# A sparse graph layer on one core: VectorE's picking of spill entries and ScalarE's use of them moved later in each tile

**Profile.** How to read it: one execution, slowest core, us unless ns; L and a number is a source line. 1 busy time by engine, 2 the same in 40 slices (tenths; PEclk the granted TensorE clock), 3 DMA queues, 4 the chain that set the end, 5 groups by cost and what they waited for, 6 DMA issues and landing times.

```text
span 1554.0 us, 14852 instructions
## 1 busy us (share of the span) xinstructions
PE 1027.5 (66%) x2900; PEld 515.3 (33%) x2932; DVE 1134.5 (73%) x2588; ACT 941.4 (61%) x1840; POOL 803.1 (52%) x807
## 2 busy tenths in 40 slices
PE   0007767877678677776778777668676677767914
PEld 0004333433334333343333333334333333333402
DVE  6688777787777877777777878877777778777443
ACT  5676565665657566675656657575765667565421
POOL 1016555655556555565555556655655555555603
PEclk9999888888888788888788889988988888888967
DMA  9999989888898888988899889988888898886511
GB/s 360 424 415 398 343 328 347 326 318 323 329 350 323 312 319 331 343 313 317 324 343 335 316 315 354 357 323 338 321 326 330 340 342 316 321 326 233 165 65 42
DMA packets 155471, 491.59 MB, mean 316 GB/s; under 512 B 27069, under 2 KB 27069, under 8 KB 151223
## 3 DMA queue, kind: packets, MB, share of 16 engines
q1 hardware_dynamic: 92672, 335.57, 56.5%
q0 software_dynamic: 62704, 155.02, 28.7%
HBM read 510.92 MB, written 33.82 MB: 351 GB/s over the span
## 4 chain that ended last, share of the span: by engine, by line
DVE 51%; another core or an unknown queue 21%; issue 15%; DMA 5%; ACT 4%; PE 2%; POOL 1%; DVEq 0%; ACTq 0%; POOLq 0%
DVE cand_word L644 18%; DVE folded L639 17%; DVE cand_index L648 6%; DMA h_scratch<-gathered_rows 3%; ACT gathered_rows L469 2%; ACT junk L482 1%; DVE entry L766 1%; PE acc L1043 1%; DVE own_entry L752 1%; DMA adj_tile<-in_adj_dram,bad_row_number 1%; DVE cand_sign L681 1%; DVE cand_index L660 1%; DVE left_word L671 1%; DVE cand_word L656 1%
## 5 line engine op out<-in xcount | busy, mean ns | idle before, releaser
L405 POOL DMA_INDIRECT gathered_rows<-h_scratch,slot_column x520 | 527.6, 1015 | 292.0 <-issue 156.9
L1043 PE MATMUL acc<-gathered_rows,diag 128*128 128x512 f32 x1040 | 540.1, 668 | 50.6 <-issue 21.1
L482 ACT ACTIVATE junk<-adj_tile,zero_unit 128x2048 bf16<-128x2048 f32 x256 | 510.8, 1995 | 4.0 <-DMA adj_tile<-in_adj_dram 4.0
L405 POOL DMA_INDIRECT gathered_rows<-h_scratch,spill_column x260 | 268.2, 1031 | 428.3 <-ACT spill_column L523 359.2
L1043 PEld LDWEIGHTS acc<-gathered_rows,diag 128*128 128x128 f32 x1040 | 232.4, 224 | 314.3 <-issue 312.6
L648 DVE FIND_INDEX8 cand_index<-cand_word,folded 128x8 uint32<-128x1024 f32 x256 | 311.5, 1217 | 0.0
L644 DVE MAX8 cand_word<-folded 128x8 f32<-128x1024 f32 x256 | 311.0, 1215 | 0.1
L639 DVE SCALAR_TENSOR_TENSOR folded<-adj_tile 128x1024 f32<-128x1024 f32 x256 | 310.4, 1213 | 0.0
L999 PE MATMUL poff<-spill_rank,lanes_before 128*128 128x1 f32 x128 | 34.4, 338 | 390.6 <-DVE spill_rank L688 385.5
L1051 PE MATMUL acc<-gathered_rows,spill_matrix 128*128 128x512 f32 x520 | 236.9, 599 | 7.2 <-issue 4.4
L752 DVE TENSOR_TENSOR own_entry<-pbrought,place_plus_one 128x96 f32<-128x96 f32 x64 | 16.4, 256 | 300.0 <-remote 266.2
(11 more groups left out here) (137 smaller groups left out, 685.4 us busy)
## 6 DMA issues: line engine op xcount, KB each, us to landing
adj_tile<-in_adj_dram SPq DMA_DIRECT2D x256, 1024.0 KB
gathered_rows<-in_x_dram SPq DMA_DIRECT2D x16, 1024.0 KB, 9.0
h_scratch<-gathered_rows SPq DMA_DIRECT2D x16, 1024.0 KB, 6.9
x_residual<-in_x_dram SPq DMA_DIRECT2D x64, 256.0 KB
out_dram<-out_tile SPq DMA_DIRECT2D x64, 256.0 KB
gathered_rows<-h_scratch,slot_column POOLq DMA_INDIRECT x520
gathered_rows<-h_scratch,spill_column POOLq DMA_INDIRECT x260
adj_tile<-in_adj_dram,bad_row_number POOLq DMA_INDIRECT x1, 12.8
```

The source lines that it names most:

```text
L405: nc.gpsimd.indirect_dma_start(out=into, out_offset=None, in_=h[:, :], in_offset=bass.IndirectOffsetOnAxis(ap=column, axis=0), bounds_chec ...
L482: nc.scalar.activation(junk[:, n % 2].rearrange("p (j c) -> p j c", j=2), both[:, :, half], ACT.Relu, bias=zero_unit[:], scale=-UP, accum_ ...
L1043: last = nc.tensor.matmul(acc[t % 2][:], diag[:, t % 2, s], slot(t % 2, s), start=False, stop=False)
```

**Timings so far.**

| what | before |
|---|---|
| median of 3 runs | 1558.02 us (1555.51 to 1566.85) |
| profiled execution, its own time | 1555.76 us |
| its span in the trace | 1554.0 us |
| busy: VectorE (DVE) | 1134.5 us, 73% |
| busy: TensorE matmul (PE) | 1027.5 us, 66% |
| busy: ScalarE (ACT) | 941.4 us, 61% |
| busy: GpSimd (POOL) | 803.1 us, 52% |
| mean DMA rate | 316 GB/s |
| chain that ended last | DVE 51%, unknown queue 21%, issue 15%, DMA 5% |

**Computes.**

```python
def layer(cur, incidence_m):
    head = (incidence_m > 0).astype(incidence_m.dtype)
    head = head / jnp.maximum(jnp.sqrt(jnp.sum(head * head, axis=-1, keepdims=True)), 1e-12)
    inc = incidence_m + head
    return (inc @ cur) / jnp.sum(inc, axis=-1, keepdims=True)

h = jnp.maximum(_layernorm(x, axis=-1), 0.0)
return x + layer(h, adj)
```

**Change tried.** VectorE's three steps of picking (find, take, sum) for tile t-2 move from the first round to the third: the first of them now stands behind the places of the second round and the own columns of tile t-1. ScalarE's spill columns and spill matrices of tile t-2 move from behind the first check to behind the third check and the owner copy of tile t-1.

```diff
@@ ScalarE @@
             for t in range(TILES + 2):
                 if t < TILES:
                     check(t, 0)
-                if t >= 2:
-                    spill_columns(t - 2)
-                    spill_matrix(t - 2)
                 if 1 <= t <= TILES:
                     roots(t - 1)
...
                     check(t, 2)
                 if 1 <= t <= TILES:
                     copy_owner(t - 1)
+                if t >= 2:
+                    spill_columns(t - 2)
+                    spill_matrix(t - 2)
                 if t < TILES:
                     check(t, 3)
@@ VectorE @@
                     low_words(p)
-                if pick:
-                    find_entry(q)
                 if scan:
                     find_values(t, 0)
                 if small:
                     values(p)
-                if pick:
-                    take_entry(q)
                 if scan:
                     find_places(t, 0)
                 if small:
                     counts(p)
-                if pick:
-                    sum_entry(q)
                 if scan:
                     fold(t, 1)
...
                     pay_columns(p)
+                if pick:
+                    find_entry(q)
                 if scan:
                     fold(t, 2)
                 if small:
                     heads(p)
+                if pick:
+                    take_entry(q)
                 if scan:
                     find_values(t, 2)
                 if small:
                     incs(p)
+                if pick:
+                    sum_entry(q)
                 if scan:
                     find_places(t, 2)
```

**Outcome.** The kernel now needs 9.3% more time.

The changed kernel took 1703.12 us (median of 10 runs, 1701.23 to 1705.84) against 1558.00 us for the kernel before; the ratio is 1.0925, with a 95% interval of 1.0901 to 1.0949. It is slower by about 145 us.

A forecast was written before the change was run, and what follows sets the result against it. The new round through ScalarE's spill columns was taken to bound the tile: 18.1 us plus 2.5 us for busy DMA, 20.6 us. That is 1.04 us less on 62 tiles, about 65 us less: 1493 us, between 1400 and 1585.

The forecast's parts named there:

- VectorE's wait of some 5 us ahead of the picking: VectorE, steady tile: the 5.26 us wait should go, as picking comes some 6.5 us later; alone allows 16.4 us a tile.
- The new round: Way from ScalarE's spill columns through GpSimd's gathers and TensorE to the owner copy, forecast at 20.6 us a tile.
- 11.2 us to the fourth own issue: GpSimd: spill columns, then four spill and four own gather issues, read before the change from 770.53 to 781.69.
- 4.8 us for the rest: TensorE and ScalarE: own products 3.67 us, search to copy 0.42 us, owner copy 0.69 us.
- The landing under load: Gathered rows' landing: 2.2 us with DMA quiet, 2.5 us added as an estimate for DMA engines 80 to 90% busy.
- The round's way goes by the own gathers alone: Round after the change: counted through spill and own gather issues, landing, own products, owner search and copy, 20.6 us.
- The strongest way to the other side: Loaded landing takes 6.5 us, round 22.4 us, 0.8 us more on 62 tiles, 1607 us; slower by over 1%: 0.28.
- VectorE's half: VectorE's later picking: its 5.26 us wait should go and ranks and own columns come earlier, with no work added.

**Why the prediction was wrong.**

The change made the kernel slower by 9.25% (1703.12 us against 1558.00 us), because ScalarE's spill columns, put behind the owner copy, close a round that needs 23.96 us a tile, where the kernel before needed 21.55 us. The round runs from the spill columns (0.97 us to the first issue) over four spill gather issues (6.19 us), their landing (5.81 us), the spill products (5.63 us), and in TensorE's queue behind them the next offsets, residual, half of the own products and the owner search, to the owner copy and the next spill columns (5.37 us). With those two ScalarE entries alone exchanged, so that the spill columns stood ahead of the copy, the kernel took 1519.00 us, 0.9815 of the kernel before. With ScalarE's half of the change alone it took 1648.27 us in a single run, 1.067 of before. The prediction was 1493 us, between 1400 and 1585 us.

- *VectorE's wait of some 5 us ahead of the picking goes, so ranks and own columns come earlier and the tile gets shorter.* The wait went: 12.2 us are left of it in the whole run, where it had been about 300 us. But it was not gained. VectorE now stands still some 6.2 us a tile further on, at the places of the spill entries, which need the reach steps and so TensorE's offsets; these stand in TensorE's queue behind the spill products, which wait for the gathers.
- *The new round, of spill columns, four spill and four own gather issues, a landing, four own products, search and copy, takes 20.6 us: 11.2 us to the fourth own issue, a landing of 2.2 us in a quiet stretch and 2.5 us more under load, 4.8 us for the rest.* That the new ScalarE order closes a round in one tile was right. The step that failed is the length of this round, above all because its terms were too small: it takes 12.97 us to the end of the fourth own issue, the landing 5.61 us, the rest 4.44 us, 23.02 us together (by the increments recorded). That alone is above the 21.55 us of the kernel before; 1.47 us on 62 tiles would be some 91 us more, an estimate. The 11.2 us were read before the change; afterwards gather issues met folds of VectorE, which lengthened them (below). The landing under load was an estimate that no row showed.
- *The round's way goes by the own gathers alone.* The sum left out the way over the spill products. TensorE works in the order of its queue and has the spill products of one tile ahead of the offsets and own products of the next. After the change it waited for the spill rows (480.8 us in 64 waits), and these products then took 5.63 us. This way is the longer one, 23.96 us, but by 0.95 us at most; the larger part of the 3.4 us by which the round was forecast too short is the terms above. At 62 tiles the 2.41 us over the kernel before are the 149 us.
- *The strongest way to the other side: the landing takes 6.5 us and the kernel 1607 us.* The direction and the closed round were right, the size was not: the landing was not as long as that, the issues were longer, and the spill products were wanting.
- *VectorE's half.* The prediction counted it as a gain. It is neither that by itself nor the main cause. Beside ScalarE's half of the change it costs: 1648.27 us with the early picking, 1703.12 us with both, and the four spill issues go from 4.90 to 6.19 us. With the spill columns ahead of the owner copy it gains, by the ratios of two chips: 1562.03 us (1.0064 of before) with the early picking, 1519.00 us (0.9815) with the late one.

What stays open: why the kernel before needs 21.55 us. In one tile of its trace TensorE works from its offsets at 771.92 to the end of the spill products at 788.67; then VectorE picks at 788.81, and its ranks release the next offsets at 793.57. The picking needs only the bring, which ended at 784.29, but the signals of the bring, of the turn of the owners and of the spill products are recorded together, at 788.79, 788.88 and 788.97 (the bring's is 4.4 us behind its last matmul in the mean); in 35 of the 42 steady tiles in which the first and the last of them are recorded they lie as close. In a stretch of twelve tiles, from 985 to 1242 us, every recorded signal of the bring came on time (0.01 us behind it), and tiles of some 16 and 27 us in turns still made 21.4 us in the mean, so this signal alone does not set the time. With ScalarE's block put back right behind the roots and the late picking kept, the round is gone, and the kernel still took 1601.69 us, 1.039 of before, with late signals of the offsets in about half of the tiles. What delays such signals no run tells. Nor was it tested whether the DMA engines, busy at 0.90 with 330 GB/s in the kernel before, hold the tile, or what the late picking does with ScalarE's order left exactly as it was.

**What to carry to other kernels.**

When an instruction is moved in an in-order queue, write down what then stands ahead of it, engine by engine, until the way comes back to the same instruction: the length of that round, not the wait seen before, can be the new bound. Follow every branch of it, in each queue also the entries of other tiles that stand in between, and take the longest. Do not carry a landing time from a quiet stretch into a busy one, nor an issue time from another order: here 2.2 us of landing at the end of the kernel became 5.6 to 5.8 us among the other loads, and four spill issues of 4.90 us became 6.19 us when some of them met folds of VectorE.

**What the runs showed of the hardware.**

**A gather issue that starts during a fold waits for the fold's end.** The timelines of VectorE and GpSimd after the change:

```profile
774.49 1.22 DVE L639 SCALAR_TENSOR_TENSOR folded<-adj_tile 128x1024 f32<-128x1024 f32 x1
...
774.54 2.04 POOL L405 DMA_INDIRECT gathered_rows<-h_scratch,spill_column  x1 [6.77 <-ACT spill_column L523]
...
784.48 1.20 DVE L639 SCALAR_TENSOR_TENSOR folded<-adj_tile 128x1024 f32<-128x1024 f32 x1
...
784.94 1.61 POOL L405 DMA_INDIRECT gathered_rows<-h_scratch,slot_column  x1 [0.30 <-issue]
```

The two issues end 0.87 us behind the ends of the folds that they began in. After the change 186 of the 780 issues began with over 0.15 us of a fold left and took 1.62 us in the mean, the other 594 took 1.00 us; before, 74 did and took 1.22 us. The 124 issues that began with as much left of a search for the largest words, which reads one tile, took 1.00 us in the mean. That the late picking puts some of the four spill issues onto the folds is the 1.3 us by which they are longer than with the early picking. The Trainium skill, "SBUF — State Buffer", section "Who interferes with whom", says that a VectorE instruction with two inputs in SBUF contends with a GpSimd instruction that reads SBUF. The fold has two such inputs, the issue reads its row numbers there, and the trace agrees where the fold began first, with 2.04 us in place of 1.00 us. In the other order no delay shows: 122 folds that began during an issue took 1.21 us, as the other 134 did.

**The spill products began at TensorE's lower clock.** Busy time in three stretches after the change (columns: stretch in us, its length, busy time and instructions of each engine, granted clock, DMA share, GB/s):

```profile
core 0: us, PE busy (x) PEld busy (x) DVE busy (x) ACT busy (x) POOL busy (x), PEclk, DMA share, GB/s
...
786.60:789.60 3.00, 2.96 (x4) 1.44 (x5) 0.36 (x1) 0.00 (x0) 2.13 (x3) 0.50 1.01 395
789.60:792.20 2.60, 2.60 (x8) 1.13 (x7) 0.00 (x0) 0.00 (x0) 1.87 (x2) 0.84 1.03 400
792.20:797.50 5.30, 5.30 (x14) 2.43 (x15) 4.35 (x11) 3.94 (x7) 0.00 (x0) 1.00 0.84 318
```

Behind the wait of 8.20 us the granted clock is 0.50 (1.2 GHz), and only in the third stretch 1.00 (2.4 GHz). The eight spill instructions took 5.55 us there, where the eight own ones at full clock took 3.60 us. So the wait for the gathers costs about 2 us more in the round than its own length. The kernel before paid in its own round too: behind its wait for the ranks the clock was 0.50 from 771.90 to 778.00, and eight own instructions from 774.22 took 5.58 us. The Trainium skill, "TensorE: Matmul & The Clock Gate", section "What's actually happening", says that the throttled level is the default and activity releases it; the rows agree.

**TensorE's signals can come long after its matmuls.** With the late picking kept and ScalarE's spill columns and matrices put right behind the roots, the offsets that TensorE ran at 763.01 were used by ScalarE at 776.42; over that run the recorded increments of the offsets lie 5.2 us behind the matmul in the mean, and 0.06 us after the change (each mean without the last one, at the kernel's end). The trace holds only a part of these records, and no run here shows the cause.
